# Two transformer layers in float32: stacked rows written by one transfer per head, another order at the layer borders, GpSimd splits in halves

**Profiler page.** How to read it: one execution, slowest core, us unless ns; L and a number is a source line. 1 busy time by engine, 2 the same in 40 slices (tenths; PEclk the granted TensorE clock), 3 DMA queues, 4 the chain that set the end, 5 groups by cost and what they waited for, 6 DMA issues and landing times.

```text
span 2053.8 us, 25605 instructions
## 1 busy us (share of the span) xinstructions
PE 1866.4 (91%) x8656; PEld 1347.6 (66%) x8656; DVE 1116.6 (54%) x2432; ACT 1060.1 (52%) x2353; POOL 703.4 (34%) x516
## 2 busy tenths in 40 slices
PE   4999999999899899898889999999988998998987
PEld 3777767775675666656467777776757756575654
DVE  6554647373755564736346465573746636455452
ACT  2464646556256473646425646464652555646363
POOL 3225243242341533333213243534314415233320
PEclk9999999999999899999779999999999999999989
DMA  4213113031130313103213131311401403121201
GB/s 159 67 42 98 42 44 90 27 99 41 52 88 22 87 47 73 42 21 109 72 62 78 37 92 42 84 56 29 122 11 52 101 9 98 42 68 37 66 7 41
DMA packets 59874, 126.20 MB, mean 61 GB/s; under 512 B 9440, under 2 KB 10464, under 8 KB 58720
## 3 DMA queue, kind: packets, MB, share of 16 engines
q1 hardware_dynamic: 59744, 124.57, 22.0%
HBM read 69.48 MB, written 4.19 MB: 36 GB/s over the span
## 4 chain that ended last, share of the span: by engine, by line
PE 69%; DVE 11%; ACT 6%; SPq 5%; issue 5%; POOL 3%; DMA 2%; DVEq 0%; ACTq 0%; POOLq 0%
PE D L905 15%; PE G L905 11%; PE U L905 8%; PE OE L999 7%; PE SS L983 6%; PE OE L905 6%; PE SS L905 6%; SPq L564 5%; PE OE L983 3%; PE OE L962 3%; PE SS L962 2%; DVE OE L826 2%; ACT OE L618 2%; ACT pr L634 2%; DMA QS<-pr 1%
## 5 line engine op out<-in xcount | busy, mean ns | idle before, releaser
L874 DVE TENSOR_TENSOR xres<-D,xres 128x512 f32<-128x512 f32 x352 | 243.1, 691 | 214.1 <-PE D L905 209.7
L634 ACT ACTIVATE pr<-SS 128x512 f32<-128x512 f32 (+3 forms) x512 | 232.2, 501 | 143.8 <-PE SS L983 135.5
L709 POOL TENSOR_TENSOR hl<-tt,hh 128x512 fp32r<-128x512 f32 x108 | 139.0, 1287 | 475.7 <-ACT hh L651 475.7
L618 ACT ACTIVATE OE<-OE,mp 128x384 f32<-128x384 f32 (+3 forms) x256 | 203.4, 795 | 104.9 <-DVE mp L826 104.0
L826 DVE CUSTOM_DVE_ANT_0 OE<-OE,mask 128x384 f32<-128x384 f32 (+3 forms) x256 | 220.5, 873 | 50.6 <-PE OE L962 49.7
L618 ACT ACTIVATE SS<-SS,mp 128x128 f32<-128x128 f32 (+3 forms) x256 | 162.2, 634 | 95.7 <-DVE mp L826 94.0
L728 POOL TENSOR_SCALAR_AFFINE_SELECT pr<-pr 128x512 f32<-128x512 f32 x128 | 81.0, 635 | 378.7 <-ACT pr L634 378.7
L826 DVE CUSTOM_DVE_ANT_0 SS<-SS,mask 128x128 f32<-128x128 f32 (+3 forms) x256 | 167.6, 673 | 64.3 <-PE SS L962 63.0
L905 PE MATMUL G<-xh,wgh 128*128 128x512 f32 x432 | 178.0, 412 | 24.0 <-DVE tt L885 22.8
L983 PE MATMUL SS<-QS,KS 98*128 98x512 f32 (+2 forms) x512 | 182.1, 413 | 14.9 <-ACT pr L634 12.3
L905 PE MATMUL D<-wdh,hh 128*128 128x512 f32 x432 | 174.2, 403 | 19.6 <-DVE xres L874 13.7
(11 more groups left out here) (123 smaller groups left out, 3733.6 us busy)
## 6 DMA issues: line engine op xcount, KB each, us to landing
KS<-pr SPq DMA_DIRECT2D x192, 128.0 KB, 2.3
QS<-pr SPq DMA_DIRECT2D x192, 128.0 KB, 2.3
raw<-in_wgate_dram SPq DMA_DIRECT2D x27, 512.0 KB, 3.7
raw<-in_wup_dram SPq DMA_DIRECT2D x27, 512.0 KB, 3.7
raw<-in_wdown_dram SPq DMA_DIRECT2D x27, 512.0 KB, 3.7
raw<-in_wqk_dram SPq DMA_DIRECT2D x16, 512.0 KB, 4.4
val<-in_x_dram SPq DMA_DIRECT2D x4, 1024.0 KB, 6.9
trig<-in_wv_dram SPq DMA_DIRECT2D x4, 1024.0 KB, 5.6
```

The source lines that it names most:

```text
L618: act.activation(s, s, ACT.Exp, bias=mp[:, c, at:at + 1], scale=-1.0, accum_out=se[:, c, at:at + 1]) \
L634: act.activation(weights(i)[:, h, skip:W], SB[(i * HG + h) % 3][:, skip:W], ACT.Exp, scale=-1.0) \
L709: pool.tensor_tensor(hl[:, fc, :], tt[:, (blk * nfc + fc) % 2, :], hh[:, fc, :].bitcast(F32), ALU.subtract) \
L874: dve.tensor_tensor(xres[:, rt, :], d[:, :], xres[:, rt, :], ALU.add).then_inc(sem["v_dfree"], 1)
```

**Old kernel.**

- time, median of 3 runs: 2057.23 us (2050.62 to 2060.08)
- the profiled execution's own time: 2055.59 us
- its span in the profile: 2053.8 us
- granted TensorE clock, mean: 0.958
- TensorE busy: 1866.4 us (91%)
- VectorE / ScalarE / GpSimd busy: 1116.6 / 1060.1 / 703.4 us
- 0 to 41 us (start): TensorE busy, clock: 10.34 us, 1.00
- 530 to 560 us (layer border): TensorE busy, clock: 26.92 us, 0.90
- 1005 to 1062 us (batch border): TensorE busy, clock: 42.53 us, 0.79
- 185 to 287 us (inside a turn): TensorE busy, clock: 98.24 us, 1.00
- chain that ended last, by engine: PE 69%, DVE 11%, ACT 6%, SyncE's queue 5%, issue 5%, POOL 3%, DMA 2%

**Reference program.**

```python
# B, T, D = 2, 1024, 512; 16 heads of 32; layer 0: 2048 hidden, layer 1: 1408 hidden
x = L0_attn_X
for layer in (0, 1):
    xn = (x - mean(x)) / sqrt(var(x) + 1e-5)            # over D
    q, k = rope(xn @ Wq.T), rope(xn @ Wk.T)             # per head
    att = softmax(causal(q @ k.T / sqrt(32))) @ (xn @ Wv.T)
    ffn = (silu(xn @ Wgate.T * gs) * (xn @ Wup.T * us)) @ Wdown.T * ds   # scales only in layer 1
    x = x + att @ Wo.T + ffn                            # both read the same xn
return x
```

**Modification.** The rows of K and Q are kept as three neighbouring buffers per projection (`parts`), so that one DMA per head fills all 96 partitions of `QS` or `KS`, for one column half at a time; the projections go by column half (K0, Q0, K1, Q1), and the second half has a semaphore of its own that the scores of the second half wait for. ScalarE writes the high part twice. The residual copy becomes a DMA from DRAM, which the adds wait for, first rows arrive and are counted by tile, GpSimd's splits go in parts of 512 columns, `v_weights` stands behind the normalization's first tiles, the split of the first feed-forward weights behind the first norms, the first projection and the first V product of a new layer are placed among the last pieces of the layer before, the constants load after the first rows, gate and up products are cut in 3 parts for 2, and the `PACE` strings are new.

```diff
-GU_PARTS = 2
+TILES = True
+DIGITS = "0123456789abcdefghijklmnopqrstuvwxyzABCDEFGHIJKLMNOPQRSTUVWXYZ"
+GU_PARTS = 3
...
-    items.append([("pv", n - 2), ("pv", n - 1), ("heads", 1)])
+    items += [[("pv", n - 2), ("pv", n - 1), ("heads", 1)] + [("x_next",)] * (l == 1 and not final)] + output(1)
...
+        pieces += rows + g1[3:] + early(1) + [piece + [("row", 1, TPC + i)] for i, piece in enumerate(d1)]
         items += norms(1, range(TPC))
+        items[-3].append(("v_weights", 1))
...
-            items[-1] += [("x_next",), ("v_weights", 0)]
             items += [[("row", 0, rt) for rt in range(TPC)] + normal(0)] + norms(0, range(TPC))
+            items[-3].append(("v_weights", 0))
...
+        pieces += g1[9:] + (early(0) if not final else []) + d1
+    first = opening(l)
+    if (b, l) != (0, 0):
+        first = [x for x in first if [x] not in early(l)]
+    return first, items, pieces
+
+
+def early(layer):
+
+    return [[("proj", 0, True)], [("values", 0, layer)]]
...
-    out += [("stats", layer, 1), ("xn", layer, TPC), ("xn", layer, TPC + 1), proj[0], values[0], values[1]] + later[0] + [values[2]]
-    out += later[1] + [values[3]]
-    out += later[2] + later[3] + [("keep", 1)] * (layer == 0)
-    out += [values[4], ("rotate", 0), proj[1], values[5], ("rotate", 1), proj[2], values[6], ("rotate", 2), proj[3], values[7],
-            ("rotate", 3)]
...
-START = [("row", 0, rt) for rt in range(TPC)] + [("stats", 0, 0), ("v_weights", 0), ("xn", 0, 0), ("xn", 0, 1)]
-START += [x for piece in norms(0, range(TPC)) for x in piece] + [("keep", 0)]
+    out = [("row", 0, rt) for rt in range(TPC, RT) if layer == 0]
+    out += [("stats", layer, 1), ("xn", layer, TPC), ("xn", layer, TPC + 1), proj[0], values[0], values[1], ("rotate", 0)]
+    out += values[2:4] + later[0] + [proj[1]] + later[1] + later[2] + later[3] + [("keep", 1)] * (layer == 0) + [values[4]]
+    return out + [*values[5:], ("rotate", 1), proj[2], ("rotate", 2), proj[3], ("rotate", 3)]
...
+START = [("row", 0, rt) for rt in range(TPC)] + normal(0)
+START += [("v_weights", 0)] + [x for piece in norms(0, range(TPC)) for x in piece] + [("first",), ("keep", 0)]
...
-STACKS = 3 * 16
+STACKS = 16
...
-        flat_l = [pr[:, a:a + NC, :].rearrange("p c n -> p (c n)") for a in (0, 6)]
-        flat_h = [pr[:, a:a + NC, :].rearrange("p c n -> p (c n)") for a in (4, 8)]
-        swapped, xn = pr[:, 2:4, :], pr[:, 12:14, :]
+        parts = [pr[:, at:at + 3, :] for at in (0, 5, 8, 11)]
+        hi_at, again, lo_at = (0, 0), (1, 2), (2, 1)
+        swapped, xn = pr[:, 3:5, :], pr[:, 14:16, :]
...
+            for rt in range(TPC):
+                sp.dma_start(val[:, rt, :], x[0, rt * P:(rt + 1) * P, :]).then_inc(d_tile[rt], 16)
+            load(sp, "A", 0, raw[:, 2, :], "raw2")
+            sp.dma_start(wv_raw, wv[0].rearrange("p (c n) -> p c n", c=KC)).then_inc(sem["d_wv"], 16)
             for s in SEMS:
                 if CREDIT[s]:
                     sp.sem_inc(sem[s], CREDIT[s])
             sp.dma_start(sc[:, :, :], scales).then_inc(d_const, 16)
             sp.dma_start(ds[:, :], down_s).then_inc(d_const, 16)
 
-            def first_rows(c):
-                sp.dma_start(val[:, c * TPC:(c + 1) * TPC, :], x[0, c * W:(c + 1) * W, :].rearrange("(t p) d -> p t d", p=P)) \
-                    .then_inc(sem[f"d_x{c}"], 16)
-
-            first_rows(0)
-            load(sp, "A", 0, raw[:, 2, :], "raw2")
-            sp.dma_start(wv_raw, wv[0].rearrange("p (c n) -> p c n", c=KC)).then_inc(sem["d_wv"], 16)
             for kind in SPLITS_OPEN[1:]:
                 load(sp, kind, 0, FIRST[kind], None)
-            first_rows(1)
+            sp.dma_start(val[:, TPC:RT, :], x[0, W:T, :].rearrange("(t p) d -> p t d", p=P)).then_inc(sem["d_x1"], 16)
...
+            def keep(n, c):
+                sp.wait_ge(sem["d_out"], n("d_out"))
+                sp.dma_start(xres[:, c * TPC:(c + 1) * TPC, :], rows(x, n, c, n.batches)).then_inc(sem[f"d_keep{c}"], 16)
...
-                if t % NC < NC - 1:
-                    return
-                qk = t // NC
-                flats = ((flat_h, flat_h, flat_l), (flat_h, flat_l, flat_h))[qk]
+                qk, c = t % 2, t // 2
+                cols = slice(c * W, (c + 1) * W)
                 sp.wait_ge(sem["g_rl"], n("g_rl", 1))
+                sp.wait_ge(sem["a_rh"], n("a_rh", 2))
                 if qk:
                     sp.wait_ge(sem["p_v"], n("p_v"))
                 for h in range(HG):
-                    for r, src in enumerate(flats):
-                        at = slice(r * DH, (r + 1) * DH)
-                        sp.dma_start((QS[at, :, h, :] if qk else KS[at, h, :]).bitcast(F32),
-                                     src[qk][h * DH:(h + 1) * DH, :]).then_inc(sem[f"d_stack{h}"], 16)
+                    sp.dma_start((QS[0:STACK, c, h, :] if qk else KS[0:STACK, h, cols]).bitcast(F32),
+                                 parts[t][h * DH:(h + 1) * DH, :, :]).then_inc(sem["d_later" if c else f"d_stack{h}"], 16)
...
-            def keep(n, c):
-                act.wait_ge(sem[f"d_x{c}"], n(f"d_x{c}", 16))
-                act.wait_ge(sem["d_out"], n("d_out"))
-                act.copy(xres[:, c * TPC:(c + 1) * TPC, :], val[:, c * TPC:(c + 1) * TPC, :]) \
-                    .then_inc(sem["a_keep"], 1)
...
-                cols = slice((t % NC) * W, (t % NC + 1) * W)
-                act.copy(flat_h[t // NC][:, cols].bitcast(F32R), flat_l[t // NC][:, cols]).then_inc(sem["a_rh"], 1)
+                qk, part = t % 2, parts[t].bitcast(F32R)
+                act.copy(part[:, hi_at[qk], :], parts[t][:, lo_at[qk], :]).then_inc(sem["a_rh"], 1)
+                act.wait_ge(sem["a_rh"], n("a_rh", 1))
+                act.copy(part[:, again[qk], :], parts[t][:, hi_at[qk], :]).then_inc(sem["a_rh"], 1)
...
-                act.wait_ge(sem["v_lse"], n("v_lse", 2))
+                act.wait_ge(sem["a_nat"], n("a_nat"))
+                act.activation(y0[:, :], se[:, c, :].bitcast(I32), ACT.Copy, scale=LN2 / 2 ** 23, bias=-(127 - 0.043) * LN2).then_inc(sem["a_log"], 1)
+                act.wait_ge(sem["a_log"], n("a_log", 1))
...
-                return pool.tensor_tensor(flat(lo), src[:, 0:SIZE[kind]], flat(hi).bitcast(F32), ALU.subtract)
-
-            for i, kind in enumerate(SPLITS_OPEN):
+                for at in range(0, SIZE[kind], W):
+                    part = slice(at, at + W)
+                    ins = pool.tensor_tensor(flat(lo)[:, part], src[:, part], flat(hi)[:, part].bitcast(F32), ALU.subtract)
+                return ins
+
+            def split_first(i):
                 pool.wait_ge(sem["a_hi"], CREDIT["a_hi"] + i + 1)
-                low(kind, FIRST[kind]).then_inc(sem["g_lo"], 1)
+                low(SPLITS_OPEN[i], FIRST[SPLITS_OPEN[i]]).then_inc(sem["g_lo"], 1)
+
+            split_first(0)
+
+            def first(n):
...
-                pool.tensor_tensor(wvl, wv_raw, wvh.bitcast(F32), ALU.subtract).then_inc(sem["g_wv"], 1)
+                for c in range(KC):
+                    ins = pool.tensor_tensor(wvl[:, c, :], wv_raw[:, c, :], wvh[:, c, :].bitcast(F32), ALU.subtract)
+                ins.then_inc(sem["g_wv"], 1)
...
             def add(n, done, rt):
-                dve.wait_ge(sem["v_dfree"], n("v_dfree"))
+                if n.fresh(rt):
+                    dve.wait_ge(sem[f"d_keep{rt // TPC}"], n(f"d_keep{rt // TPC}"))
+                if n.close(rt):
+                    dve.wait_ge(sem["v_dfree"], n("v_dfree"))
...
                     pe.wait_ge(sem[f"d_stack{h}"], n(f"d_stack{h}"))
-                if t < 4:
+                if t == 0:
                     pe.wait_ge(sem["v_al"], n("v_al"))
                     pe.wait_ge(sem["a_val"], n("a_val"))
+                if t < 4:
+                    held = 1 if n.turns == 0 else 3
+                    pe.wait_ge(sem["v_swap"], n("v_swap", min(0, t - held)))
                 elif c == 0:
                     pe.wait_ge(sem["a_nat"], n("a_nat", -3))
                 elif t == HG * TPC:
+                    pe.wait_ge(sem["d_later"], n("d_later"))
```

More of the change, by code:

```diff
@@ L199, in plan @@
         g1, d1 = ([[x for x in p if x[0] != "w"] for p in q] for q in (g1, d1))
-    pieces += g0[:GU_PARTS] + late + g0[GU_PARTS:] + g1[:GU_PARTS]
+    pieces += g0[:3] + late + g0[3:] + g1[:3]
     if l == 0:
@@ L203, in plan @@
         rows[-1] += normal(1)
-        pieces += rows + g1[GU_PARTS:] + output(1) + [piece + [("row", 1, TPC + i)] for i, piece in enumerate(d1)]
+        pieces += rows + g1[3:] + early(1) + [piece + [("row", 1, TPC + i)] for i, piece in enumerate(d1)]
         items += norms(1, range(TPC))
+        items[-3].append(("v_weights", 1))
     else:
@@ L208, in plan @@
         d1[-1].append(("store", 1))
-        pieces += d0 + g1[GU_PARTS:3 * GU_PARTS]
+        pieces += d0 + g1[3:9]
         if not final:
-            items[-1] += [("x_next",), ("v_weights", 0)]
```

(115 more changed lines are left out.)

62 lines of the change are left out of this document (29 added, 33 removed).

**Outcome.**

| | before | changed |
|---|---|---|
| time, median | 2057.74 us (2050.62 to 2060.08, 4 runs) | 1999.12 us (1996.87 to 2002.70, 4 runs) |
| span of the profiled execution | 2053.8 us | 1995.2 us |
| granted TensorE clock, mean | 0.958 | 0.966 |
| TensorE busy | 1866.4 us | 1846.7 us |
| ScalarE busy | 1060.1 us | 1091.1 us |

The account below looks back on a forecast made before the run. TensorE was taken to bound the kernel, busy for 1866.4 of 2053.8 us. Gains of 8 + 10 + 10 + 7 + 20 = 55 us were to bring 2057 to 2002 us, range 1962 to 2032.

Parts of the forecast that it names:

- Start: Kernel's opening: normalization no longer beside GpSimd's weight split, 4 us, with rows by tile and undisturbed statistics 8 us off.
- Layer borders: Two borders between layers: the same 4 us each as at the start, with an early projection as filler, 10 us together.
- Batch border: Between batches: output store (8.51 us) and ScalarE's copy (1.90 us) leave the path to the normalized rows, 10 us.
- 7 us of clock for all borders: Batch and layer borders: shorter gaps win back 7 us of lowered TensorE clock (granted 0.79 and 0.90 there).
- Turns: Twelve turn ends and four openings: most of a 19.3 us wait goes, freed pieces give 5 to 10; 20 net.
- The way to the other side: Inside turns: ScalarE's extra copies (32 us) lengthen rotations, new piece placement leaves gaps; about 2070 us, slower chance 0.05.

**Why the prediction came out right, and where its terms were off.**

The forecast was 2002 us, and 1999 were measured. The total is right by compensation: 35 us were put down to start and borders, which gave 18.6 by themselves, and 20 us to the turns, where the rest of about 38 us came from. "Pieces" are in the following the parts into which the feed-forward products are cut, to stand between the steps of the attention.

**Start, 8 us forecast: right for the mechanism, less in the full change.** The mechanism was that VectorE's normalization is stretched while GpSimd splits weights, 5.18 us for two operations against 1.00 us without. With only the start and the borders changed in the old kernel, the first opening ended at 66.7 us for 75.5, 8.8 us earlier. The trace agrees on the cause: three statistics operations that took 2.2 us each beside GpSimd's split take 0.17 us. The Trainium skill, "SBUF — State Buffer", section "SBUF: two separate sides", describes the port pair that VectorE and GpSimd share as an exclusive lock that one of them gets for a whole instruction; 5.18 us beside a split of 4.73 us agree with that. Loading rows by tile gave nothing, since the statistics wait until 13.3 us (10.1 before) for constants that land later. In the full change the opening ends at 73.0 us, with 14 more matmuls done (about 3 us). The other 3 us are lost with the rest of the change, its new order of the opening among it, a cost for which the forecast had no term.

**Layer borders, 10 us forecast for two: off.** The step "the same 4 us each, and an early projection as filler" took the removed wait for a gain. With start and borders alone the two layers with those borders took 3.8 us less and 1.2 us more. TensorE's 6.8 us for the normalized rows at the first border became 2.3 us, but it then waited 3.5 us for a split that stood behind the moved split of Wv on GpSimd. The wait was moved to the next consumer of the same engine. More of what this border gave was the clock, 1.00 for 0.93 (2.2 us).

**Batch border, 10 us for the path, and 7 us of clock for all borders: off.** The step was that the normalized rows stand behind the store of the output (8.51 us) and a copy on ScalarE (1.90 us), and that the time of both goes with them. Alone, the layer with this border gained 1.9 us. The reading itself was wrong: TensorE transposed the first normalized rows at 1027.64 us, before the store had landed at 1029.24. What the store and the copy held up was ScalarE's copy of these transposed rows, which started at 1031.12 us. Without them it starts 1.1 us after the transposes do, so an estimate from these rows is that about 2.4 us could be won there, not 10. Measured from the last head copy of the turn it came 16.2 us later, for 17.3. A link of the chain can only be won down to the next later path, here VectorE's statistics and feed-forward steps, and the chain doesn't show that one. The clock over this border was 0.87 for 0.85 with start and borders alone. In the full change it was 0.93, and the border took 75.8 us for 78.6 with 14 more matmuls in it: together about 6 us. So the clock came back, about 4 us here and 2 us at the first layer border, but at this border only together with the rest of the change.

**Turns, 20 us forecast: right in sign, too small, and the parts wrong.** Forecast were most of the 19.3 us in which TensorE waited for the stacked rows of K and Q, and 5 to 10 us from pieces that no longer have to cover this wait. With all of the new transfers, orders and borders but the old cut and places of the pieces the kernel took 2035.6 us, against 2036.9 with the start and borders alone: the shorter way to the scores, together with the early projection, the second copies and the other small changes, gives 1 us, inside the noise. The direct waits did go (18.6 us with start and borders alone, none in the list then), but the first matmuls of the gate pieces waited 14.4 us for GpSimd's split of the weights, for 1.5, and the first opening ended 6 us later (with 10 more matmuls in it, about 2 us). The new cut and places of the pieces give 36.5 us.

**The main cause** is thus the new places of the feed-forward pieces together with their cut in three: 36.5 of 58.6 us (2035.6 to 1999.1), all of it in layer 1, whose spans fell from 494.6 to 474.3 and from 444.6 to 422.7 us, while layer 0 took 3 and 4 us more. Measured is also that neither part carries it: new places with the old cut took 2037.7 us and old places with the new cut 2033.9. What the new places do is seen in the waits: TensorE waited 55.8 us for operands of the pieces with the old places and cut, and 24.1 us in the changed kernel. How the finer cut acts is not shown, since with the new places in two parts these waits were as short (20.5 us). That layer 1 has the most to gain, because it has 792 feed-forward matmuls where layer 0 has 1152 and yet spent up to 42 of them in front of the first scores of a turn, is an argument and was not tested. The conversions hit the places within two matmuls only, so how much of the interplay is such a small misfit stays open.

**What makes it possible** is the shorter way, one transfer per head and the first column half ahead of the second. With three transfers per head the same placement took 2179.2 us, with scores that wait for both halves 2140.1 us, for 2054.9 of the kernel before beside them. The parts can't be added up: the shorter way without the new places is worth about nothing, the new places with either half of it taken back cost 85 to 124 us over the kernel before, and all together gain. Neither of the two is the old way itself (the first has 48 transfers per turn where the old kernel has 24); the new places in the old kernel were not run.

**The way to the other side**, ScalarE's second copies, is longer than was reckoned: the 64 copies take 0.62 us each, 39.8 us in all, for 32. (ScalarE's busy time grew from 1060.1 to 1091.1 us only, as the four residual copies of 1.9 us left it.) But with them and the old placement the kernel took 2035.6 us, no more than the 2036.9 us of the one without them.

**What to carry to other kernels.**

Where filler covers a wait, shortening the wait can gain nothing until the filler is moved; and how fine the filler is cut can decide whether it fits its new places, so cut and place are to be tried together. Compare two traces over stretches of equal work rather than by sums of waits: here the waits for the shortened transfers fell by 11 us while 58 were gained, in other places. Before a link of the critical chain is counted as a gain, look at what really stood behind it, for the path that is nearly as late, and for who stands behind the moved work on the engine that does it.

**What the runs showed of the hardware.**

A DMA issue on SyncE took 0.62 to 0.69 us for 32 partitions and 0.64 to 0.73 us for 96 (12 in 7.49 and 8.29 us, 4 in 2.56 and 2.91 us), and its landing 2.3 us with 128 KB and 3.3 us with 192 KB: rows put into one transfer cost nearly nothing at the issuer.

Four GpSimd subtractions of 512 columns took 5.05 us where one of 2048 took 4.73 us, and two took 2.49 us for one of 1024 in 2.34 us, so cutting GpSimd's work costs about 7% of it. VectorE gets in between: operations of 128x4 elements in SBUF took 2.2 us each beside subtractions of 1024 columns and 1.2 us each beside subtractions of 512. The same operations, each with an operand in PSUM, took 0.17 us beside subtractions of 512.

Moving 256 KB of constants behind 2.5 MB of loads raised their time to land from 2.9 to 5.0 us, and held VectorE 3.2 us longer, for operands that its first real work doesn't use.
